# A recommender tower regrouped: units of 16 samples, gram matmuls in strips of 32 columns, singly fetched rows in the last unit

### What is the reference?

```python
e = jnp.stack([tbl_0[ids[:, 0]], ..., tbl_31[ids[:, 31]]], axis=1)   # 512 x 32 x 256
iu, ju = jnp.triu_indices(32, k=1)
z = jnp.einsum('bnd,bmd->bnm', e, e)[:, iu, ju]                       # 512 x 496
h = jnp.concatenate([z, dense_ctx], axis=1)                           # 512 x 512
h = jnp.maximum(h @ W_top1 + b_top1, 0.0)                             # W_top1 512 x 512
h = jnp.maximum(h @ W_top2 + b_top2, 0.0)                             # W_top2 512 x 256
y = h @ W_top3                                                        # W_top3 256 x 1
```

### What was edited?

The unit of work is now 16 samples in all four parts of the fields: one gather brings 8 fields of 16 samples, and four gathers make a unit. The eviction puts the transposed columns in order of sample and field. A gram matmul takes the 32 columns of one sample, and four samples write to the four strips of 32 PSUM partitions. The samples come to layers 1 to 3 in batches of 8, 8, 8, 4, 2 and 2 units. For the last two batches layer 1 is computed with the samples as the stationary columns, in four strips that each sum a part of the products; a matmul with a stacked identity then adds the four strips and turns the result. The rows that SP fetches singly are the first two parts of the last unit. The dense features go straight into dots, all loops are unrolled, the gathered rows live in a ring of 8 units, and all row numbers are computed ahead. VectorE's program, which is left out here, mirrors ScalarE's. The core of the diff, without its blank lines:

```diff
+STRIPS = 4
...
+UNIT = 16
+UNITS = SAMPLES // UNIT
+PARTS = FIELDS // JO
+SLOTS = UNIT // STRIPS
+RING = 8
+HELD = 3
+SPREADS = [(4 * n, 4) for n in range(7)] + [(28, 2), (30, 1), (31, 1)]
+BATCHES = [(0, 8), (8, 8), (16, 8), (24, 4), (28, 2), (30, 2)]
+STRIPPED = (4, 5)
+SINGLE = [(UNITS - 1, 0), (UNITS - 1, 1)]
+SINGLE_ROWS = len(SINGLE) * P
...
+        emb = sbuf("emb", [P, RING, PARTS, DIM])
+        emb_single = sbuf("emb_single", [P, len(SINGLE), DIM])
+        embT = sbuf("embT", [P, HELD, CHUNKS, UNIT, FIELDS])
+        dots = sbuf("dots", [P, JO, SAMPLES])
...
+        gram_ps = [psum(f"gram_ps{r}", [P, 4 * SLOTS, FIELDS]) for r in range(2)]
+        mlp_ps = [psum(f"mlp_ps{r}", [P, 512]) for r in range(2)]
...
+        own = [[ps[:, :, :].rearrange("d g s -> d (g s)") for ps in embT_ps[r]] for r in range(2)]
+        shared = [ps[:, :] for ps in mlp_ps]
+        def banks(b, stage):
+            if b < len(BATCHES) - 1:
+                return shared
+            return own[1] if stage == "h1" else own[0]
+        def part_ps(b, h):
+            return banks(b, "part")[h][:, 0:HIDDEN1 // 2]
+        def h1_ps(b, m):
+            n = UNIT * BATCHES[b][1]
+            return banks(b, "h1")[m // 2][:, n * (m % 2):n * (m % 2 + 1)]
+        def h2_ps(b, m):
+            return banks(b, "h2")[m][:, 0:UNIT * BATCHES[b][1]]
+        def y_ps(b, first, n):
+            return banks(b, "y")[0][0:1, first:first + n]
+        def columns(b):
+            first, n = BATCHES[b]
+            return slice(UNIT * first, UNIT * (first + n))
+        def spread(copy, k, t, q, *args):
+            first, n = SPREADS[k]
+            skip = 1 if q == 0 else 0
+            n_slots = SLOTS * n
+            src = gram_ps[k % 2][FIELDS * t:FIELDS * (t + 1), 0:n_slots, JO * q + skip:JO * (q + 1)]
+            at = UNIT * first + n_slots * t
+            dst = dots[FIELDS * q:FIELDS * (q + 1), skip:JO, at:at + n_slots]
             return copy(dst, src.rearrange("i g j -> i j g"), *args)
+        def evict(copy, u, c, *args):
+            src = embT_ps[u % 2][c][:, :, :].rearrange("d g (s f) -> d g s f", f=JO)
+            dst = embT[:, u % HELD, c, :, :].rearrange("d s (g f) -> d g s f", f=JO)
+            return copy(dst, src, *args)
...
+            for u in range(UNITS):
+                if u >= RING:
+                    pool.wait_ge(transposed, u - RING + 1)
+                for g in range(PARTS):
+                    if (u, g) in SINGLE:
+                        continue
+                    if u == 0:
+                        pool.wait_ge(rows_ready, g + 1)
+                    pool.indirect_dma_start(
+                        emb[:, u % RING, g, :], None, tables,
+                        bass.IndirectOffsetOnAxis(rows[:, g, u:u + 1], 0),
+                    ).then_inc(emb_here[u % RING][g], 16)
...
+            def take_part(b):
+                act.wait_ge(part_done, 2 * (b - STRIPPED[0]) + 1)
+                act.activation(part_sb[:, 0:HIDDEN1 // 2], part_ps(b, 0), ACT.Copy).then_inc(part_act, 1)
...
+            for u in range(UNITS):
+                take_embT(u)
+                if u in (9, 17, 25):
+                    clip_h2(u // 8 - 1)
+                    take_y(u // 8 - 1)
+                if u == 29:
+                    clip_h2(3)
+                    take_y(3)
+                for k, (first, n) in enumerate(SPREADS):
+                    if first + n - 1 == u:
+                        place_dots(k)
+                if u in (8, 16, 24):
+                    clip_h1(u // 8 - 1)
+                if u == 28:
+                    clip_h1(3)
+                if u == 30:
+                    take_part(4)
+                    clip_h1(4)
+            clip_h2(4)
+            take_part(5)
+            take_y(4)
+            clip_h1(5)
+            clip_h2(5)
+            take_y(5)
...
+            def transposes(u, parts):
+                if parts[0] == 0 and u >= 2:
+                    pe.wait_ge(embT_dve, u - 1)
+                    pe.wait_ge(embT_act, u - 1)
+                for g in parts:
+                    if (u, g) in SINGLE:
+                        n = SINGLE.index((u, g))
+                        pe.wait_ge(single_here[n], 16 * P)
+                        src = emb_single[:, n, :]
+                    else:
+                        pe.wait_ge(emb_here[u % RING][g], 16 * (u // RING + 1))
+                        src = emb[:, u % RING, g, :]
                     for c in range(CHUNKS):
+                        last = pe.transpose(embT_ps[u % 2][c][:, g, :], src[:, P * c:P * (c + 1)],
+                                            ident[:, :])
+                if parts[-1] == PARTS - 1:
+                    last.then_inc(transposed, 1)
+            def gram(u):
+                k = spread_of(u)
+                pe.wait_ge(embT_dve, u + 1)
+                pe.wait_ge(embT_act, u + 1)
+                if k >= 2 and u == SPREADS[k][0]:
+                    pe.wait_ge(dots_dve, k - 1)
+                    pe.wait_ge(dots_act, k - 1)
+                for s in range(SLOTS):
+                    slot = SLOTS * (u - SPREADS[k][0]) + s
+                    for c in range(CHUNKS):
+                        for t in range(STRIPS):
+                            e = embT[:, u % HELD, c, STRIPS * s + t, :]
+                            last = pe.matmul(gram_ps[k % 2][FIELDS * t:FIELDS * (t + 1), slot, :], e, e,
+                                             start=(c == 0), stop=(c == CHUNKS - 1))
                 last.then_inc(gram_done, 1)
...
+            def dots_here(b):
+                k = spreads_until(sum(BATCHES[b]))
+                pe.wait_ge(dots_dve, k)
+                pe.wait_ge(dots_act, k)
+                if b == len(BATCHES) - 1:
+                    pe.wait_ge(embT_dve, UNITS)
+                    pe.wait_ge(embT_act, UNITS)
+                elif b >= 1:
+                    pe.wait_ge(y_ready, b)
+            def layer1(b):
+                dots_here(b)
                 for m in range(M1):
                     for j in range(JO):
+                        last = pe.matmul(h1_ps(b, m), w1[:, j, P * m:P * (m + 1)], dots[:, j, columns(b)],
                                          start=(j == 0), stop=(j == JO - 1))
+                    if m % 2 == 1:
+                        last.then_inc(h1_done, 1)
+            def layer1_strips(b):
+                dots_here(b)
+                half = HIDDEN1 // 2
+                for h in range(2):
+                    for j in range(0, JO, STRIPS):
+                        for t in range(STRIPS):
+                            last = pe.matmul(part_ps(b, h)[FIELDS * t:FIELDS * (t + 1), :],
+                                             dots[:, j + t, columns(b)],
+                                             w1[:, j + t, half * h:half * (h + 1)],
+                                             start=(j == 0), stop=(j == STRIPS))
+                    last.then_inc(part_done, 1)
+            def gather_strips(b):
+                done = b - STRIPPED[0] + 1
+                for m in range(M1):
+                    if m == 0:
+                        pe.wait_ge(part_act, done)
+                    if m == 2:
+                        pe.wait_ge(part_dve, done)
+                    last = pe.matmul(h1_ps(b, m), part_sb[:, P * m:P * (m + 1)], ident4[:, :],
+                                     start=True, stop=True)
+                    if m % 2 == 1:
+                        last.then_inc(h1_done, 1)
...
+            transposes(0, (0, 1, 2, 3))
+            for u in range(1, UNITS - 1):
+                transposes(u, (0,))
+                gram(u - 1)
+                if u == 9:
+                    pe.wait_ge(dense_here, 16)
+                    pe.wait_ge(w1_here, 16 * JO)
+                    pe.wait_ge(w2_here, 16)
+                    pe.wait_ge(w3_here, 16)
+                    pe.wait_ge(ident4_ready, 1)
+                if u in (9, 17, 25):
+                    layer1(u // 8 - 1)
+                if u == 29:
+                    layer1(3)
+                transposes(u, (1, 2, 3))
+                if u in (9, 17, 25):
+                    layer2(u // 8 - 1)
+                    layer3(u // 8 - 1)
+                if u == 29:
+                    layer2(3)
+                    layer3(3)
+            u = UNITS - 1
+            transposes(u, (0,))
+            gram(u - 1)
+            layer1_strips(4)
+            transposes(u, (1,))
+            gather_strips(4)
+            transposes(u, (2, 3))
+            gram(u)
+            layer2(4)
+            layer1_strips(5)
+            layer3(4)
+            gather_strips(5)
+            layer2(5)
+            layer3(5)
```

More of the change, by code:

```diff
@@ L52, in sem @@
             return ctx.enter_context(nc.semaphore(name))
[L54 to L64, removed]
+        ids_sb = sbuf("ids_sb", [P, PARTS * UNITS + 2 * PARTS], int32)
+        rows = sbuf("rows", [P, PARTS, UNITS], int32)
+        single_sb = sbuf("single_sb", [1, 3 * SINGLE_ROWS], int32)
```

(207 more changed lines are left out.)

156 lines of the change are left out of this document (34 added, 122 removed).

### What did one profiled run look like?

How to read it: one execution, slowest core, us unless ns; L and a number is a source line. 1 busy time by engine, 2 the same in 40 slices (tenths; PEclk the granted TensorE clock), 3 DMA queues, 4 the chain that set the end, 5 groups by cost and what they waited for, 6 DMA issues and landing times.

```text
span 182.1 us, 4106 instructions
## 1 busy us (share of the span) xinstructions
PE 137.7 (76%) x1104; PEld 130.6 (72%) x1104; DVE 82.1 (45%) x334; ACT 76.2 (42%) x323; POOL 119.8 (66%) x131
## 2 busy tenths in 40 slices
PE   0040459975979999855979999858999997787695
PEld 0030359965979979744979899758899896776694
DVE  4000026875180228834360349735721297389301
ACT  0012105865170237734261247635621286388301
POOL 2777777777777777777777777777777777740000
PEclk9999999999699999999699999978999999999999
DMA  1359943433334334334333334343343343320000
GB/s 16 86 149 338 373 140 109 117 100 113 110 97 121 102 104 119 101 104 116 95 113 112 98 114 106 101 117 103 105 117 99 108 118 96 110 86 7 0 0 0
DMA packets 8483, 19.67 MB, mean 108 GB/s; under 512 B 2882, under 2 KB 3266, under 8 KB 8468
## 3 DMA queue, kind: packets, MB, share of 16 engines
q0 software_dynamic: 6048, 16.52, 31.5%
q1 hardware_dynamic: 1988, 2.99, 5.1%
q10 hardware_dynamic: 432, 0.00, 0.1%
HBM read 19.51 MB, written 0.00 MB: 107 GB/s over the span
## 4 chain that ended last, share of the span: by engine, by line
POOL 36%; PE 23%; issue 14%; DVE 11%; DMA 10%; SPq 3%; POOLq 1%; ACT 0%; DVEq 0%
POOL emb L179 36%; PE gram_ps L359 10%; DVE dots L136 8%; DMA emb<-in_tables,rows 5%; DMA dense<-in_dense_t 5%; PE mlp_ps L369 4%; PE gram_ps L369 4%; PE embT_ps L343 3%; DVE embT L262 3%; PE mlp_ps L379 2%; SPq L145 2%; DMA ids_sb<-in_ids 1%; POOLq L44 1%; DVE rows L254 1%; SPq L146 1%
## 5 line engine op out<-in xcount | busy, mean ns | idle before, releaser
L179 POOL DMA_INDIRECT emb<-in_tables,rows x126 | 119.3, 947 | 40.6 <-issue 37.5
L359 PE MATMUL gram_ps<-embT 128*128 128x128 f32 x512 | 67.7, 290 | 4.7 <-DVE embT L262 4.3
L359 PEld LDWEIGHTS gram_ps<-embT 128*128 128x128 f32 x512 | 64.7, 205 | 6.1 <-DVE embT L262 4.9
L136 ACT ACTIVATE dots<-gram_ps 32x32 f32<-32x32 f32 (+3 forms) x272 | 50.2, 185 | 36.8 <-PE gram_ps L359 33.8
L343 PE MATMUL embT_ps<-ident,emb 128*128 128x128 f32 x256 | 38.0, 295 | 32.9 <-DMA emb<-in_tables,rows 32.9
L136 DVE COPY dots<-gram_ps 32x32 f32<-32x32 f32 (+3 forms) x272 | 51.2, 188 | 19.3 <-PE gram_ps L359 15.4
L343 PEld LDWEIGHTS embT_ps<-ident,emb 128*128 128x128 f32 x256 | 31.3, 151 | 35.8 <-DMA emb<-in_tables,rows 24.9
L262 DVE COPY embT<-embT_ps 128x512 f32<-128x512 f32 (+1 forms) x34 | 22.3, 660 | 32.9 <-DMA dense<-in_dense_t 20.1
L202 ACT ACTIVATE embT<-embT_ps 128x512 f32<-128x512 f32 (+1 forms) x34 | 19.5, 572 | 25.1 <-PE embT_ps L343 24.6
L369 PE MATMUL mlp_ps<-dots,w 128*128 128x128 f32 x128 | 15.3, 278 | 4.4 <-DVE dots L136 4.4
L369 PEld LDWEIGHTS mlp_ps<-dots,w 128*128 128x128 f32 x128 | 14.6, 192 | 5.2 <-issue 3.1
(11 more groups left out here) (14 smaller groups left out, 10.8 us busy)
## 6 DMA issues: line engine op xcount, KB each, us to landing
emb<-in_tables SPq DMA_DIRECT2D x256, 1.0 KB
w<-in_w SPq DMA_DIRECT2D x8, 256.0 KB, 5.3
emb<-in_tables,rows POOLq DMA_INDIRECT x126, 2.8
w<-in_w SPq DMA_DIRECT2D x1, 512.0 KB, 8.8
ids_sb<-in_ids SPq DMA_DIRECT2D x1, 65.0 KB, 2.1
dense<-in_dense_t SPq DMA_DIRECT2D x1, 32.0 KB, 8.3
w<-in_w ACTq DMA_DIRECT2D x1, 1.0 KB, 1.9
b<-in_b ACTq DMA_DIRECT2D x1, 2.0 KB, 1.8
```

Source lines behind the costliest of these rows:

```text
L136: return copy(dst, src.rearrange("i g j -> i j g"), *args)
L179: pool.indirect_dma_start(emb[:, slot, :], None, tables, bass.IndirectOffsetOnAxis(rows[h][:, g:g + 1], 0),).then_inc(signal(k, slot), 16)
L359: last = pe.matmul(gram_ps[n % 2][:, g, :], e, e, start=(c == 0), stop=(c == CHUNKS - 1))
```

### How fast was the old version?

| what | value |
|---|---|
| median of 3 runs | 187.02 us (185.56 to 187.13) |
| the profiled execution's own time | 183.91 us |
| its span in the trace | 182.1 us |
| TensorE busy with matmuls | 137.7 us (76%) |
| GpSimd busy | 119.8 us (66%) |
| VectorE busy | 82.1 us (45%) |
| ScalarE busy | 76.2 us (42%) |
| mean granted clock of TensorE | 0.972 |

### What did the forecast say?

GpSimd's gathers were taken to pace the kernel until about 160 us, then the tail decides: its terms, summed from 163 us, end at about 177.5, some 4.5 to 5 us earlier. Predicted time 182.2 us, range 178.8 to 187.0.

### Faster or slower?

The kernel now needs 4.9% more time.

The rearranged kernel takes 195.09 us (median of 4 runs, 194.69 to 197.52) against 186.29 us before (185.41 to 187.13): a ratio of 1.0491, 95% interval 1.0397 to 1.0586. It is slower, where 182.2 us was forecast. The profiled execution of the kernel after was the longest of its four and that of the kernel before shorter than its four, so single rows tell where the time goes, and the medians how much it is.

The account below looks back on a forecast made before the run.

Parts of the forecast that it names:

- The gathers go on as before, the last some 0.7 us earlier: GpSimd's 126 gathers, kept in number and size: the last starts at 160.55 us or up to 0.7 us earlier.
- The strips run side by side in the array: Layer 1 strips in the tail: four running side by side take 1.0 us, against 3.8 us in sequence.
- the rival that they might not: Strips not overlapping: each strip stage 3.8 us, twice, two grams about 1 us more each; about 189 us; no separate chance.
- "TensorE has time to spare under the gathers": Before the tail: the new gram matmuls may cost a little more or less under the gathers without changing the time.
- "After the change only 32 samples are left": Tail after the last gather: only 32 samples remain, where layer 1 for 128 samples took 7.5 us before.
- the strip stage ahead of the last transposes holds them until about 166 us: Tail on TensorE: strips of batch 4, queued ahead of the last transposes, hold them from 163 until about 166 us.
- The rest of the sum, 11.5 us from the last transposes to the end: Tail from about 166 us: transposes, eviction, gram, spreading, strips, regathering, clip, remaining layers and store, ending at about 177.5 us.

### Why was the prediction wrong?

The main cause of the loss: TensorE's granted clock fell to 0.50 (1.2 GHz) at about 156 us, just as TensorE became the engine that decides the time, and stayed there beyond 180 us. With matmuls added that do nothing but fill TensorE's idle time, and all else as in the changed kernel, the kernel took 187.26 us instead of 195.09. Its ratio to the kernel before fell from 1.0491 to 1.0090, so the clock accounts for some four fifths of the loss, an estimate from these two. The rest of the loss, and of the gain that was hoped for, lies in what TensorE has queued ahead of its last transposes.

- **The gathers go on as before, the last some 0.7 us earlier.** Right: it starts at 159.88 us, before at 160.55, as the first does (3.45 against 4.09 us), and the 126 gathers take 947 ns each in both.
- **The strips run side by side in the array.** Right, and the rival that they might not did not happen. A gram of 64 instructions of 32 columns takes 0.76 us at full clock, and a strip stage of 32 instructions of 256 columns 1.93 us; at the 0.12 us per 128 columns of layer 1 before (3.84 us for 32 instructions) that stage in sequence would be 7.7 us, an estimate. The Trainium skill, TensorE: Matmul & The Clock Gate, section "Part 3: Packing small matmuls — row/col tiling", says that matmuls with few output rows run concurrently when each writes to another strip of 32 PSUM partitions; the trace agrees, by these 1.93 us. The term was put at 1.0 us, too small by 0.9, since one float32 matmul is two instructions in the trace (32 for 16 matmuls). For the same reason the rival, that the strips run in sequence at 3.8 us each, was priced at half of this estimate; and with the 3.8 its own terms add up to some 189.8 us, not 189.
- **"TensorE has time to spare under the gathers", so a change of its work there costs nothing.** This step failed. The gathers hid the time but not the clock. In the kernel before the mean granted clock was 0.972; with grams of 32.1 us in all instead of 67.7 it was 0.784, with 0.50 in long stretches. In the middle that cost nothing, because the gathers pace the kernel there. In the tail it did: between 152 and 156 us TensorE was busy for 1.61 of 4 us, with a wait of 2.39 us on an eviction in it, then the clock fell, and layer 1 of the fourth batch, nearly all of it at 0.50, took 13.6 us for 64 samples. With 128 columns instead of 64 (half of them computed twice) the clock came back within the stretch, which took 9.04 us, and the kernel took 189.43 us. At 1.00 throughout, with TensorE's idle time filled, the 64 columns took 7.36 us. The Trainium skill, TensorE: Matmul & The Clock Gate, section "Part 1: The HAM clock gate", calls the throttled level the default that activity releases; the trace agrees in that with the added work the clock stood at 1.00 from 156 to 164 us, where it had been 0.50. It differs in that the changed kernel's rows have TensorE busy for all of the 16 us from 156 to 172, and the clock stayed at 0.50; there the measurement decides. Nor does an idle stretch always cost the clock: from 152 to 156 us the kernel before was busy for 1.81 of 4 us, with a wait of 2.19 us, and stayed at 1.00. What it takes besides is open.
- **"After the change only 32 samples are left" once the last rows are there, and the strip stage ahead of the last transposes holds them until about 166 us.** This step failed too, on its own account. The 64 samples of the fourth batch pass through layers 1 to 3 on TensorE between the transposes of units 28 and 30, ahead of that strip stage, and the sum had no term for it. The last transposes began at 184.14 us. At full clock too they were 7 us late: with 128 columns in the fourth batch, one added matmul of 512 columns ahead of each unit from 10 to 28 and two ahead of unit 29, its layer 1 took 7.41 us from 155.07, layer 2 a further 1.95 us, the rest of unit 30 was transposed at 166.74 us and the last transposes began at 173.24. By the same trace the rows of unit 30 could have been there at some 160.5 us (its last gather starts at 157.69, and a gather lands 2.8 us later). With layer 1 of the fourth batch cut to an eighth in the changed kernel it took 184.56 us (one run), 10.5 us less, with the clock still at 0.50 up to 168 us: that stretch is what the tail waits for. These 10.5 us and the 7.8 that filling TensorE's idle time gave back are not to be added: of the 13.6 us of the stretch some 6.3 are the clock's, since at 1.00 it took 7.36.
- **The rest of the sum, 11.5 us from the last transposes to the end.** Right in total: from 184.14 us to the end of the span at 195.7 it is 11.6 us, and in the run with 128 columns and the added matmuls, from 173.24 to 184.8, 11.6 as well. In part that is luck, as single terms missed both ways: at full clock the gram took 0.76 where 1.5 was put, the strips 1.93 where 1.0 was, layer 2 1.99 where 1.1 was. Eviction (0.69), spreading (1.61) and the store (1.54 us to the end of the span) hold. Had the rest of unit 30 been transposed at 160.5 instead of 166.74 us in that run, the last transposes would start near 167 and the end be near 178.6 us, an estimate, close to the 166 and 177.5 of the forecast. No run shows it: the one meant to, with layer 1 of the fourth batch cut to an eighth and two added matmuls ahead of each unit, took 186.73 us, because the added matmuls had made TensorE late.

The forecast failed not by the price of the new instructions but by taking two things as free: the idle time of an engine, and its queue.

### What carries over to other kernels?

Idle time of TensorE may not be free when TensorE decides the time later: before work is taken from it in a stretch that another engine paces, read the granted clock of that stretch and of the one behind it, and price the tail at half speed as well. Where an engine takes its work in the order written, as TensorE did here, a batch that is cut smaller still stands whole ahead of whatever is queued behind it; lay out the queue from the last transfer backwards before crediting a smaller last batch.

### What was not expected of the hardware?

- Doubling the columns of a stretch of matmuls made it shorter: 64 instructions of 64 columns took 13.6 us, nearly all of it at a granted clock of 0.50, and 64 of 128 columns with the same weight loads 9.04 us, as the clock came back within them. At 1.00 both take the same, 7.36 and 7.41 us.
- A gram in strips costs 12 ns an instruction (0.76 us for 64), but TensorE was not fed at that rate for long: with every gram of units 0 to 28 computed three times over, 43.1 us passed ahead of gram instructions in waiting on nothing but issue, up to 2.8 us at once, and the time was 280.05 us. One of the queues for instructions moved 0.84 MB there, in packets of 16 KB, against 0.36 MB in the changed kernel. In the trace each of the 23 waits of 1 us or more ahead of a gram ends 1.3 to 1.5 us after such a packet has landed. So TensorE most likely waited for its instructions to be fetched; no run changed the fetching alone.
